# Rounded weights copied on chip behind the keys, and the low-bit sums moved to later steps

## The diff under test

The four cast DMAs of GpSimd are gone. SyncE copies the pieces from `ffn_f32` (already in SBUF) to `w_hi`, one behind the keys of each of the units 2, 3, 4 and 5, whose bits are taken as they are. The 8 sums of the low bits move from steps 1 to 10 to steps 14 to 52, and the flag from step 18 to step 60.

```diff
-FLAG_STEP = 18
-
-HIGH_STEPS = (6, 7, 8, 9)
-LOW_SUMS = (1, 2, 3, 5, 6, 7, 9, 10)
+FLAG_STEP = 60
+
+HIGH_AFTER = (2, 3, 4, 5)
+LOW_SUMS = (14, 19, 25, 30, 36, 41, 47, 52)
@@ SyncE, after the four key DMAs of unit u
+                if u in HIGH_AFTER:
+
+                    n = HIGH_AFTER.index(u)
+                    piece = slice(n * W_CUT, (n + 1) * W_CUT)
+                    sp.wait_ge(w_in[n], 16)
+                    sp.dma_start(w_hi[:, piece].bitcast(F32), ffn_f32[:, piece]).then_inc(w_hi_in[n], 16)
@@ GpSimd
-            def weights_high(n):
-
-                piece = slice(n * W_CUT, (n + 1) * W_CUT)
-                pool.wait_ge(w_in[n], 16)
-                pool.dma_start(w_hi[:, piece], ffn_w[:, piece]).then_inc(w_hi_in[n], 16)
-
             for s in range(END):
-                if s in HIGH_STEPS:
-                    weights_high(HIGH_STEPS.index(s))
```

## What the kernel has to compute

```python
x = x + layernorm(attention(layernorm(x)))     # rotary q and k, causal softmax, projection, biases
x = x + layernorm(ffn(layernorm(x)))

def ffn(x):                                    # tlin(x, w, s) = (x @ w.T) * s, w ternary (-1, 0, 1)
    h = silu(tlin(x, w1, s1)) * tlin(x, w2, s2)
    h = gelu(tlin(h, h1, sh1))                 # exact gelu
    h = gelu(tlin(h, h2, sh2))
    return tlin(h, w3, s3)
```

## Where the time went without the edit

| | before |
|---|---|
| time, median of 3 runs | 176.07 us (175.93 to 176.12) |
| span of the profiled execution, slowest core | 174.5 us (the eight cores: 171.6 to 174.5) |
| TensorE busy, share of the span | 149.3 us, 86% |
| VectorE, ScalarE, GpSimd busy | 126.1, 112.8, 73.3 us |
| HBM read, written | 6.89 MB, 0.52 MB |
| sum_low (L848) on ScalarE | 23.6 to 32.5 us, between the copies out of PSUM |
| cast DMAs issued by GpSimd (L439) | 34.0 to 36.4 us |
| flag matmul (L565) | 37.6 to 37.8 us |

### Its profile

How to read it: one execution, slowest core, us unless ns; L and a number is a source line. 1 busy time by engine, 2 the same in 40 slices (tenths; PEclk the granted TensorE clock), 3 DMA queues, 4 the chain that set the end, 5 groups by cost and what they waited for, 6 DMA issues and landing times.

```text
span 174.5 us, 2919 instructions; the slowest of 8 cores (171.6 to 174.5 us)
## 1 busy us (share of the span) xinstructions
PE 149.3 (86%) x932; PEld 104.7 (60%) x932; DVE 126.1 (72%) x471; ACT 112.8 (65%) x220; POOL 73.3 (42%) x113
## 2 busy tenths in 40 slices
PE   3979879570998999999999989799999998999920
PEld 3939745460664567566557455465578786787900
DVE  4468699965458979889775996639849738567881
ACT  3932599771379787877677676667555297874810
POOL 8358607999322141413206493425744380202020
PEclk9999999998589999999999999999999999999985
DMA  4899102099810020202002000000000000000102
GB/s 124 170 285 315 30 0 60 20 235 221 253 42 18 2 60 4 60 0 60 4 6 58 0 4 0 0 0 4 0 0 0 0 4 0 0 2 0 60 4 64
DMA packets 4384, 9.46 MB, mean 54 GB/s; under 512 B 912, under 2 KB 2320, under 8 KB 4368
## 3 DMA queue, kind: packets, MB, share of 16 engines
q1 hardware_dynamic: 3216, 5.78, 12.2%
q0 software_dynamic: 576, 2.88, 6.5%
q10 hardware_dynamic: 576, 0.59, 1.4%
HBM read 6.89 MB, written 0.52 MB: 42 GB/s over the span
## 4 chain that ended last, share of the span: by engine, by line
PE 47%; ACT 19%; DVE 12%; issue 8%; DMA 5%; POOL 4%; ACTq 1%; SPq 1%; POOLq 1%; DVEq 0%
PE banks L618 9%; PE banks L583 8%; PE banks L599 7%; PE banks L650 7%; PE banks L651 6%; DMA alone_all<-kT_flat 5%; PE banks L503 3%; ACT work L848 3%; DVE banks L1117 3%; PE banks L497 3%; ACT alone_all L948 2%; DVE work L1174 2%; DVE work L1171 1%; ACT probs L822 1%; PE banks L525 1%
## 5 line engine op out<-in xcount | busy, mean ns | idle before, releaser
L1117 DVE CUSTOM_DVE_ANT_0 banks<-banks,later 128x128 f32<-128x128 f32 (+3 forms) x128 | 59.4, 517 | 14.3 <-PE banks L583 14.3
L822 ACT ACTIVATE probs<-banks 128x512 f32<-128x512 f32 (+1 forms) x88 | 45.8, 560 | 14.1 <-PE banks L599 14.1
L583 PE MATMUL banks<-alone_all,qT_all 128*128 128x512 f32 (+1 forms) x88 | 39.0, 451 | 6.6 <-DMA alone_all<-kT_flat 4.2
L451 POOL TENSOR_SCALAR_AFFINE_SELECT probs<-probs 128x512 f32<-128x512 f32 x32 | 20.2, 638 | 45.0 <-ACT probs L822 44.9
L599 PE MATMUL banks<-qT_exp,alone_all 128*128 128x128 f32 (+3 forms) x128 | 34.7, 329 | 1.2 <-issue 0.8
L583 PEld LDWEIGHTS banks<-alone_all,qT_all 128*128 128x128 f32 x88 | 16.9, 193 | 24.1 <-DVE rowmax L1117 12.9
L599 PEld LDWEIGHTS banks<-qT_exp,alone_all 128*128 128x128 f32 x128 | 22.6, 193 | 4.4 <-issue 1.9
L618 PE MATMUL banks<-probs,v_sb 128*32 128x128 f32 (+3 forms) x256 | 22.9, 454 | 0.9 <-POOL probs L451 0.5
L377 POOL TENSOR_TENSOR rstd<-veps,neg_half 128x4 f32<-128x4 f32 x8 | 8.5, 1062 | 27.0 <-DVE veps L1039 27.0
L1117 DVE DVE_READ_ACCUMULATOR2_ANT rowmax<- 128x1 f32 x128 | 17.8, 139 | 0.0
L651 PE MATMUL banks<-alone_all,w_hi 128*128 128x512 f32 (+1 forms) x48 | 16.5, 357 | 0.0
(11 more groups left out here) (127 smaller groups left out, 262.2 us busy)
## 6 DMA issues: line engine op xcount, KB each, us to landing
ffn_f<-ffn_w SPq DMA_DIRECT2D x4, 704.0 KB, 10.0
w_hi<-ffn_w POOLq DMA_DIRECT2D x4, 704.0 KB, 10.1
alone_all<-kT_flat SPq DMA_DIRECT2D x28, 64.0 KB, 2.0
out<-x_sb SPq DMA_DIRECT2D x4, 128.0 KB, 1.9
x_sb<-x SPq DMA_DIRECT2D x1, 256.0 KB, 5.0
wqkv<-qkv_w ACTq DMA_DIRECT2D x1, 192.0 KB, 3.0
qkvb<-qkv_b ACTq DMA_DIRECT2D x1, 192.0 KB, 4.4
x_sb<-x ACTq DMA_DIRECT2D x1, 128.0 KB, 2.8
```

Source lines behind the costliest of these rows:

```text
L451: nc.gpsimd.affine_select(out=diag, in_=diag, compare_op=ALU.is_ge, fill=0.0, base=0, pattern=[[0, PER], [1, P]], channel_multiplier=-1).t ...
L583: nc.tensor.matmul(banks[:, BANK_S + n % SRING, 0:len(heads) * nk], qT_max[:, u % 2, qt * P:nk], kT[:, u % KRING, heads[0]:heads[-1] + 1, ...
L822: nc.scalar.activation(probs[:, kt, heads[0]:heads[-1] + 1, 0:nq], banks[:, BANK_E + n % ERING, 0:len(heads) * nq].rearrange("p (h n) -> p ...
L1117: last = nc.vector.tensor_tensor_reduce(score, score, later[:, (TILES - 1 - qt) * P:], 1.0, MASKED, ALU.add, ALU.max, rowmax[:, b, qt, hea ...
```

## Forecast, written ahead of the run

Bound by the wait for unit 2's keys, delayed by casts on the DMA engines, then by VectorE. 176.1 - 6.7 + 1.5 + 0.4 + 0.6 = 171.9; expected 171.7 us, 8 times in 10 between 169.2 and 174.2.

## On the chip

New time over old: 0.9748, so faster.

| | before | after |
|---|---|---|
| time, median of 4 runs | 176.09 us (175.93 to 176.49) | 171.73 us (171.27 to 172.43) |
| ratio | | 0.9748, 95% interval 0.971 to 0.9786 |
| spans of the eight cores, profiled execution | 171.6 to 174.5 us | 168.5 to 170.2 us |
| slowest core, its granted clock | core 3, 0.964 | core 2, 0.980 |

What follows compares the result with a forecast made beforehand.

Steps and rivals of the forecast that it cites:

- Without the casts unit 2 starts 3.5 us sooner: Wait for unit 2's keys: they land about 6.6 us sooner; VectorE's maxima then limit, start near 40 instead of 43.5.
- TensorE saves another 2.8 to 3.4 us of half clock: Behind the start of unit 2: the next 5.6 us of TensorE work at half clock should take about half.
- The flag at step 18 costs 1.5 us: VectorE's maxima of unit 1, until about 41.5: some 1.5 us come from the flag standing in its way.
- "TensorE no longer comes out of a pause": TensorE at unit 2: without the pause, the following half-clock work speeds up, another 2.8 to 3.4 us gained.
- Sums early cost nothing: Sums in their early place, 0.77 us each: they delay ScalarE only where VectorE sets the pace.
- Sums late: Moved sums on ScalarE: steps 25 and 30 cost 1.5 us, steps 36 to 52 about 0.4 together, first two nothing.
- Flag at step 60: TensorE's transposes of step 62 wait until VectorE has freed the bank: 0.6 us.
- The slower end: Slow 704 KB copies hold the DMA engines; stall returns for units 3 to 5, 3 us each, ending at 178.5; slower 0.07.
- The gross gain: Sooner start of unit 2 plus TensorE's saved half-clock time, before the costs of sums and flag: near 6.7 us.

## Afterwards

### Why the prediction was right

171.7 us was forecast, 171.73 measured. The main cause of the 4.4 us is that four 704 KB weight casts no longer fill the DMA engines when the keys of attention unit 2 are sent. In the kernel before, the last of these 64 KB key DMAs took 8.61 us instead of 2.0, TensorE stood still from 40 to 42 us and then worked at a granted clock of 0.50 (1.2 GHz) until about 49. After, the longest key DMA takes 3.1 us. Three experiments bear on it. With the casts left in place and only the sums and the flag moved, nothing was gained: 176.55 us beside 175.47. With the sums and the flag moved and the casts kept, but issued one by one a few steps behind the keys, the kernel took 171.96 us, the same as the whole change on that chip (171.99). Copying on chip rather than casting from HBM is therefore not what gains; issuing it at another time is. With only the casts replaced, the slow key DMAs were gone (2.4 us at most on the slowest core), but only 2.5 of the 4.4 us came: the rest also needs the flag moved, as said below.

Point by point:

- *Without the casts unit 2 starts 3.5 us sooner, since VectorE's row maxima hold it until near 40 us, and TensorE saves another 2.8 to 3.4 us of half clock: 6.7 us gross.* Right in sum, wrong in the split. On the slowest cores the first matmul on the keys of unit 2 starts at 38.44 us instead of 43.57, 5.1 us sooner. The first products with V behind it (step 23) come 5.60 us sooner (46.08 to 40.48), and the next 11 steps, which took 12.31 us at a clock still partly low, would take 10.98 at full clock without the sums: together 6.9 us, of which only 1.8 is the clock's part.
- *The flag at step 18 costs 1.5 us.* On a core that kept its clock it cost 1.2: the products of step 23 start at 40.84 us with the flag at step 18 and at 39.65 with it at step 60, sums early and casts replaced in both. On the slowest core it cost more: with the casts replaced and the flag left, the kernel took 172.9 us; with the flag moved as well, 171.3.
- *"TensorE no longer comes out of a pause", hence no half clock.* This held on six of eight cores. On two the granted clock still fell to 0.50 from 34 to about 37 us, after TensorE had worked 1.38 of 2 us from 30 and 1.68 from 32. They reach step 23 about 1 us late, and the time is that of the slowest core. The step rested on the slowest core of the kernel before, which was at full clock until its pause; six of the eight cores there had fallen to 0.50 at 32 to 36 us already, ahead of any wait for the keys.
- *Sums early cost nothing, since VectorE sets the pace there.* This step failed. With the casts replaced and a late flag but the sums early, ScalarE was busy 2.00 of 2 us from 30 us and TensorE, which waited 1.0 us for it, only 0.95, and five of eight cores fell to half clock; the slowest reached step 23 at 41.71 us instead of 40.48. VectorE was busy 1.93 of 2 us there in both kernels: the sums did not delay it, they thinned out TensorE's work before the clock fell. That the thinning is the cause of the fall is argued: it came on 17 of 24 cores with the sums early and on 11 of 40 with them late.
- *Sums late: 1.5 us in steps 25 and 30, 0.4 behind, nothing for the first two.* The two sums cost 1.27 us (12.25 against 10.98) and those behind 0.27. The sum of step 19 lies on the chain of waits (0.77 us at 38.48), so it was not free by itself; what it cost was not measured alone.
- *Flag at step 60: 0.6 us.* Mis-sized: the 11 steps around it (56 to 67) took 12.09 us instead of 10.89, and still 12.08 with the sums early, so 1.2 us. With the flag at step 58, TensorE's 0.75 us wait for VectorE was gone and these steps took 11.48. Half of the price is that wait; the other 0.6 us stood at the flag's own matmuls and a wait for ScalarE ahead of them, which the forecast left out.
- *The slower end, copies that hold the next keys.* It did not come: a copy lands in 3.5 us, and the keys of the next unit are issued 7 to 10 us behind it.

That the total came out so close is luck. The gross gain was 0.2 us larger than forecast, the late sums 0.4 us cheaper, the flag 0.6 us dearer, and 0.1 us came in the steps behind; the forecast of 171.7 also stood 0.2 us below its own sum of 171.9, without a reason given; and the runs of the kernel after spread from 171.27 to 172.43.

The Trainium skill, DMA: Bandwidth & Descriptors, "Queues, rings and completion order", states that each DMA engine takes turns between the queue rows it has work for, a packet at a time. The trace agrees as far as it goes: the key DMA got through in the middle of the casts (34.9 to 43.5 us, the casts' traffic lasting to about 47), but in 8.6 us instead of 2.0.

### What to carry to other kernels

A bulk transfer without a deadline is placed by the small transfers that have one: issue it just behind them, one piece at a time. In this kernel its kind, a cast from HBM or a copy on chip, then hardly mattered. When work is moved off a busy stretch, price it on every engine that waits in the new place, here TensorE for a register flag's bank. Price a wait of TensorE twice, as time and as clock, on the slowest of the cores: here a pause 1 to 2 us longer, or another engine's filler work that thins its matmuls out, went with an end several us later. And look at the clock of every core before trusting one page, for the slowest core need not show what the others went through.

### What the runs showed of the hardware that was not expected

- TensorE's granted clock can fall without a long pause. With the casts replaced, the flag late and the sums left early, core 5 had 0.95 of 2 us busy from 30, 1.55 from 32 (clock 0.80 there), and 0.50 from 34, although it was then busy 2.00 of 2 us; its longest wait for another engine from 28 to 36 us was 1.1 us. Half clock lasted until about 40.
- The same program does it on some cores and not on others: in the whole change on two of eight in one profiled run and on four in another, with the same busy times up to 32 us. On core 3 of the kernel after 1.68 of 2 us busy at 32 left the clock at 1.00, on core 2 the same 1.68 ended in 0.50. The Trainium skill, TensorE: Matmul & The Clock Gate, Part 1, says that the activity monitor behind the clock does not reset when a kernel starts, so that the point of change depends on its phase. The cores' differences agree with that; no run here shows the phase itself.
- In one execution, with only the sums and the flag moved, the cores ended between 169.1 and 175.8 us. The four that kept their clock ended within 0.5 us of each other; the four late ones waited 1.9 to 3.3 us for the keys and worked at half clock behind it, two of them also in a second stretch.
- Four casts issued within 2.4 us landed after 10.1 us (median), one at a time after 4.9, the on-chip copy of the same 704 KB after 3.5.
